# New orders for a hybrid convolution, attention and mixture-of-experts kernel: explicit first and last turns, ten staging slots, smaller first load

**Trace summary.** One profiled execution on the slowest core, in us unless ns is written; L12 is line 12 of the kernel. 1 busy time (PEld: TensorE's weight loads), 2 busy tenths in 40 slices (PEclk: granted clock), 3 DMA queues, 4 the chain that ended last, 5 costly groups with the idle time before them and its releaser, 6 DMA issues.

```text
span 1066.1 us, 20148 instructions
## 1 busy us (share of the span) xinstructions
PE 958.8 (90%) x8240; PEld 858.4 (81%) x8240; DVE 616.8 (58%) x1662; ACT 429.0 (40%) x810; POOL 210.6 (20%) x183
## 2 busy tenths in 40 slices
PE   3737785999999999999989999999989999999898
PEld 2536564989888988988888988988888898988897
DVE  4486536753777447753777447753767447644422
ACT  3513411653246513652246513652246423631322
POOL 1020002011230123011230123011221114011222
PEclk9686896899999999999999999999989999899899
DMA  6210000000100000000100000000000000000000
GB/s 219 89 40 1 1 21 1 1 2 1 31 11 1 1 31 2 11 1 1 32 10 2 1 31 2 11 1 3 29 11 1 2 11 2 10 2 11 10 8 14
DMA packets 14235, 17.87 MB, mean 17 GB/s; under 512 B 1056, under 2 KB 12576, under 8 KB 14144
## 3 DMA queue, kind: packets, MB, share of 16 engines
q1 hardware_dynamic: 14144, 16.58, 4.8%
HBM read 12.38 MB, written 4.19 MB: 16 GB/s over the span
## 4 chain that ended last, share of the span: by engine, by line
PE 77%; ACT 6%; DVE 3%; issue 1%; POOL 1%; POOLq 0%; DVEq 0%; ACTq 0%
PE ring L1294 7%; PE g_ps L493 5%; PE d_ps L493 5%; PE u_ps L493 4%; PE d_ps L495 4%; PE u_ps L494 4%; PE d_ps L494 4%; PE g_ps L495 4%; PE g_ps L494 4%; PE u_ps L495 4%; PE ring L1172 3%; PE num L1200 3%; PE ring L493 3%; PE ring L1405 3%; PE ring L1277 2%; PE ring L494 2%
## 5 line engine op out<-in xcount | busy, mean ns | idle before, releaser
L645 POOL TENSOR_TENSOR hl<-hb,hh 128x512 fp32r<-128x512 f32 x96 | 127.5, 1328 | 551.1 <-ACT hh L787 551.1
L493 PE MATMUL d_ps<-hh,down_h 128*128 128x256 f32 x384 | 115.1, 300 | 19.1 <-POOL hl L645 19.1
L493 PE MATMUL g_ps<-xf_h,gate_h 128*128 128x256 f32 x352 | 111.3, 316 | 0.4 <-DVE hb L1147 0.3
L787 ACT ACTIVATE hh<-hb 128x512 fp32r<-128x512 f32 x96 | 60.4, 629 | 124.5 <-DVE hb L1147 112.6
L495 PE MATMUL d_ps<-hh,down_l 128*128 128x256 f32 x384 | 108.4, 282 | 0.0
L494 PE MATMUL d_ps<-hl,down_h 128*128 128x256 f32 x384 | 108.2, 282 | 0.0
L493 PE MATMUL u_ps<-xf_h,up_h 128*128 128x256 f32 x352 | 101.1, 287 | 0.0
L494 PE MATMUL u_ps<-xf_l,up_h 128*128 128x256 f32 x352 | 101.0, 287 | 0.0
L495 PE MATMUL g_ps<-xf_h,gate_l 128*128 128x256 f32 x352 | 101.0, 287 | 0.0
L495 PE MATMUL u_ps<-xf_h,up_l 128*128 128x256 f32 x352 | 100.8, 286 | 0.0
L494 PE MATMUL g_ps<-xf_l,gate_h 128*128 128x256 f32 x352 | 100.8, 286 | 0.0
(11 more groups left out here) (253 smaller groups left out, 2284.7 us busy)
## 6 DMA issues: line engine op xcount, KB each, us to landing
x_s<-in_x SPq DMA_DIRECT2D x16, 256.0 KB, 2.8
out_x<-kept SPq DMA_DIRECT2D x16, 256.0 KB, 2.2
shared<-in_gateT SPq DMA_DIRECT2D x4, 384.0 KB, 8.3
shared<-in_upT SPq DMA_DIRECT2D x4, 384.0 KB, 3.8
shared<-in_down SPq DMA_DIRECT2D x4, 384.0 KB, 4.1
cheb_s<-in_cheb SPq DMA_DIRECT2D x3, 256.0 KB, 5.2
shared<-in_wqkvT SPq DMA_DIRECT2D x2, 384.0 KB, 6.8
constants<-in_consts SPq DMA_DIRECT2D x1, 417.0 KB, 4.7
```

Of the source, the lines that this page charges most:

```text
L493: eng.matmul(ps, wh, xh, start=start, stop=False, **how)
L645: pool.tensor_tensor(hl[:, j % 2, :], hb, hh[:, j % 2, :].bitcast(F32), ALU.subtract).then_inc(*ffn_pool.mark(f"lo{j}"))
L787: act.activation(hh[:, j % 2, :], hb, ACT.Copy).then_inc(*ffn_act.mark(f"hi{j}"))
```

**Timings so far.**

- median of three executions: 1072.17 us
- the profiled execution's own time: 1067.88 us
- its span in the trace: 1066.1 us
- TensorE (PE) busy: 958.8 us, 90%
- VectorE (DVE) busy: 616.8 us, 58%
- ScalarE (ACT) busy: 429.0 us, 40%
- GpSimd (POOL) busy: 210.6 us, 20%
- mean granted TensorE clock: 0.941 of full speed
- read from and written to HBM: 12.38 MB, 4.19 MB

**Computes.**

```python
# 1. spatial-temporal graph convolution ("conv"), on group-normed x
lhs  = einsum('bnft,n->btf', xn, U1) @ U2;  rhs = einsum('f,bnft->bnt', U3, xn)
E    = softmax(V_e @ sigmoid(lhs @ rhs + b_e))            # 16 x 16 per image
x_tat = einsum('bnfj,bjt->bnft', xn, E)
S    = softmax(V_s @ sigmoid(prod2(x_tat; W1, W2, W3) + b_s))   # 256 x 256 per image
out  = sum over k of einsum('mn,bmn,bmft->bnft', cheb[k], S, xn) @ Theta[k]
y    = relu(res(xn) + conv_1x3(relu(out)))
x1   = layernorm over t of y, * gamma + beta, + x         # "tail"
# 2. causal linear attention, 16 heads of 16, on layer-normed tokens ("attn")
num, den = running sums of phi(k) v, phi(k);  x2 = x1 + (num / den) @ Wo.T + bo
# 3. mixture of experts on layer-normed tokens: top 4 of 16 experts in 2 of 4 groups ("route"),
#    16 experts of width 64 and a shared one of width 512 ("ffn")
out = x2 + (silu(xf @ gate) * (xf @ up) * combine) @ down
```

**Change tried.** The list of steps is laid anew. The opening now covers pairs 0 to 2 up to the place where the repeated body begins, and the closing covers pairs 6 and 7, both with the pair written at each step ("1:gn"); the body is repeated for turns 2 to 6 where it was repeated for turns 1 to 6. Steps of different chains change places; the order within a chain stays as it was. In the opening, gn of the next pair stands ahead of z2 of this one, z2 and z3 of pair 1 stand around the steps nrm2, xn0, xn1 and lg of pair 0, and ffn steps begin behind 2:xg and 0:r2. There are ten staging slots of 768 columns in place of seven of 1024, and the last piece is staged in `kept`. The constants are loaded in two transfers, their first 256 columns ahead of the small parameters, and the waits for them are divided accordingly. Not shown below are the waits that go with that: TensorE waits for `first` at its start, for `small` at M, VectorE for `rest` at xT1, GpSimd for `small` at xb.

```diff
--- before.py
+++ after.py
@@ -89,26 +89,34 @@
 
 
 CHAINS["ffn"] = ffn_steps()
-FIRST = {"conv": "gn", "tail": "xb", "attn": "tok0", "route": "tk0", "ffn": "gu0"}
-AHEAD = {"conv": 1, "tail": 1, "attn": 0, "route": 0, "ffn": -1}
+FIRST = {"conv": "gn", "tail": "xb", "attn": "tok0", "route": "tk0"}
+AHEAD = {"conv": 1, "tail": 1, "attn": 0, "route": 0}
+TURNS = (2, PAIRS - 2)
 
 OPENING = """
-    gn xg xT0 tok0 tok1 nrm M xT1 r4 Y0 xl0 xl1 prod Epre Eexp k0 k1 lg silu v1 Erep q0 v0 kt r3 q1 xb lr dent kv p2
-    rd S00 sp0 rv0 V00 cb S01 sp1 st0 rv1 at0 V01 S10 Y1 V10 st1 r1 o0 o1 S11 tc0 V11 tc1 at1 z1 r2 wo0 wo1 tk0 tk1 z2
-    nrm2 z3 xn0 exp xn1
+    0:gn 0:xg 0:xb 0:xT0 0:M 0:xT1 0:Y0 0:prod 0:Epre 0:Eexp 0:Erep 0:lr 0:p2 0:sp0 0:rv0 0:sp1 0:st0 0:rv1 0:Y1 0:st1
+    0:o0 0:o1 0:tc0 0:tc1 0:z1 1:gn 0:z2 0:z3 1:xg 0:tok0 1:xT0 0:tok1 0:nrm 1:M 1:xT1 1:Y0 0:xl0 0:xl1 1:prod 1:Epre
+    1:Eexp 0:k0 0:k1 1:Erep 0:v1 0:q0 0:v0 0:kt 1:lr 0:q1 1:p2 0:dent 0:kv 0:rd 0:S00 1:sp0 1:rv0 0:V00 0:S01 1:sp1
+    1:st0 1:rv1 0:at0 0:V01 1:Y1 1:st1 1:o0 0:S10 1:o1 1:xb 0:V10 0:S11 1:tc0 0:V11 1:tc1 2:gn 0:at1 1:z1 0:wo0 0:wo1
+    0:tk0 0:tk1 0:nrm2 1:z2 0:xn0 0:xn1 0:lg 1:z3 1:tok0 1:tok1 0:r1 1:nrm 2:xg 0:r2 +1 1:xl0 1:xl1 +1 2:xT0 2:M 0:r3
+    +1 1:k0 1:k1 1:v1 2:xT1 +2 2:Y0 1:q0 1:v0 1:kt 1:q1 +1 2:prod 0:silu +1 0:r4 +1 2:Epre 1:dent 0:cb 1:kv +3 1:rd
+    2:Eexp +2 2:Erep +2 1:S00 +2 2:lr +2 1:V00 2:p2 +1 1:S01 +1 0:exp +1 2:sp0 +1 2:rv0 2:sp1 +1 2:st0 +1 2:rv1 +2
+    1:at0 1:V01 +1 1:S10 +2 2:Y1 +2 2:st1 +2 2:xb 2:o0 2:o1 2:tc0 2:tc1 +2 2:z1 1:V10 1:S11 +1 1:V11 +1 1:at1 2:z2 +1
+    1:wo0 1:wo1 +1 1:tk0 1:tk1 +4 1:nrm2 +1 2:z3 +1 1:xn0 1:xn1 1:exp +1
 """
 
 BODY = """
-    +1 tok0 +1 gn tok1 +1 lg r1 +1 nrm xg r2 +1 xT0 M xl0 xl1 +1 r3 xT1 +1 Y0 k0 k1 +1 v1 q0 v0 kt +1 q1 prod silu +1
-    r4 +1 Epre dent cb kv +1 rd +1 Eexp +1 S00 +1 Erep +1 lr +2 p2 +2 sp0 +2 rv0 sp1 +1 st0 V00 +2 rv1 +1 S01 +2 Y1 +2
-    st1 +3 xb o0 o1 at0 V01 S10 +1 tc0 tc1 V10 z1 +1 S11 +2 V11 at1 +2 z2 wo0 +1 wo1 +3 tk0 tk1 +4 nrm2 z3 +2 xn0 xn1
-    +1 exp
+    +1 tok0 tok1 lg +1 gn nrm +1 r1 +1 xg xT0 r2 +1 M +1 xl0 xl1 xT1 +1 r3 +1 Y0 k0 k1 v1 q0 v0 kt +1 q1 prod silu r4
+    +2 Epre dent cb kv +1 rd +2 Eexp S00 +1 Erep +1 lr +2 p2 +2 sp0 +2 rv0 sp1 +1 st0 V00 +2 rv1 +1 Y1 +2 st1 o0 +2
+    S01 +1 at0 +1 o1 +1 V01 S10 +1 tc0 xb +1 tc1 V10 z1 S11 +2 V11 +3 at1 z2 +1 wo0 wo1 +2 tk0 tk1 +5 nrm2 z3 +1 xn0
+    xn1 +1 exp
 """
 
 CLOSING = """
-    +1 gn o0 tok0 tok1 nrm +2 xT0 st1 lg r1 xl0 xl1 +1 r2 +1 r3 k0 Y1 +1 k1 silu xb z1 v1 +1 rv0 r4 lr +1 q0 z2 v0 kt
-    q1 +3 xg Epre cb sp0 dent kv +1 p2 Erep +2 rd +3 tc0 +1 o1 S00 +1 st0 +2 V00 +1 S01 +1 at0 V01 +1 Eexp Y0 +2 S10
-    +3 sp1 prod V10 +2 S11 +1 rv1 V11 +2 at1 +3 wo0 +1 xT1 +2 wo1 tc1 +3 tk0 tk1 +2 M +1 nrm2 +2 z3 +1 xn0 xn1 exp +1
+    +1 7:tok0 7:tok1 6:lg +1 7:nrm +1 6:r1 +2 7:xl0 7:xl1 +2 6:r2 +1 6:r3 7:k0 7:k1 7:v1 7:q0 7:v0 7:kt 7:q1 6:silu +2
+    6:r4 +1 7:dent 6:cb 7:kv +1 7:rd +2 7:S00 +3 7:V00 +1 7:S01 +4 7:at0 7:V01 7:S10 +3 7:V10 +1 7:S11 +1 7:V11 +5
+    7:at1 +3 7:wo0 +4 7:wo1 +4 7:tk0 7:tk1 +5 7:nrm2 +1 7:xn0 7:xn1 7:exp +2 7:lg +1 7:r1 +2 7:r2 +1 7:r3 +1 7:silu +1
+    7:r4 +4 7:cb +42
 """
 
 
@@ -117,33 +125,27 @@
     return next(c for c in CHAINS if name in CHAINS[c])
 
 
-def body(text):
-
-    flat = []
-    for name in text.split():
-        flat += ["step"] * int(name[1:]) if name[0] == "+" else [name]
-    if "step" not in flat:
-        return flat
-    at = flat.index("lg")
-    slots = [i for i in range(at, len(flat)) if flat[i] == "step"] + [i for i in range(at) if flat[i] == "step"]
-    for i, name in zip(slots, ffn_steps(), strict=True):
-        flat[i] = name
-    return flat
-
-
-FLAT = body(BODY)
-
-
 def program():
 
     out = []
-    for turn in range(-1, PAIRS + 2):
-        flat = body(OPENING if turn < 1 else BODY if turn < PAIRS - 1 else CLOSING)
+    steps = [(p, n) for p in range(PAIRS) for n in ffn_steps()]
+
+    def put(pair, name):
+        if name[0] == "+":
+            n = int(name[1:])
+            out.extend(steps[:n])
+            del steps[:n]
+        else:
+            out.append((pair, name))
+
+    for word in OPENING.split():
+        put(int(word.split(":")[0]) if ":" in word else None, word.split(":")[-1])
+    flat = BODY.split()
+    for turn in range(TURNS[0], TURNS[1] + 1):
         for i, name in enumerate(flat):
-            c = chain_of(name)
-            pair = turn + AHEAD[c] - (FIRST[c] in flat and i < flat.index(FIRST[c]))
-            if 0 <= pair < PAIRS:
-                out.append((pair, name))
+            put(None if name[0] == "+" else turn + AHEAD[chain_of(name)] - (i < flat.index(FIRST[chain_of(name)])), name)
+    for word in CLOSING.split():
+        put(int(word.split(":")[0]) if ":" in word else None, word.split(":")[-1])
     names = [n for c in CHAINS for n in CHAINS[c]]
     assert sorted(out) == sorted((p, n) for p in range(PAIRS) for n in names)
     for c in CHAINS:
@@ -153,12 +155,12 @@
 
 
 PROGRAM = program()
+ORDER = [n for q, n in PROGRAM if q == PAIRS // 2]
 
 
 def in_order(chain, results):
 
-    at = FLAT.index(FIRST[chain])
-    return [r for n in FLAT[at:] + FLAT[:at] if n in CHAINS[chain] for r in results.get(n, "").split()]
+    return [r for n in ORDER if n in CHAINS[chain] for r in results.get(n, "").split()]
 
 
 def chunks_of(j):
@@ -175,8 +177,8 @@
 GROUPS = [f"{b}{lc}" for b in range(2) for lc in range(2)]
 NO_TILE = ["xg", "Eexp", "rv0", "rv1", "nrm", "nrm2", "at0", "at1", "exp", "silu"] + ["V" + g for g in GROUPS] + CHAINS["tail"] + CHAINS["ffn"] + "lg r1 r2 r3 r4 cb".split()
 RING = 4
-SLOTS = 7
-SLOT = 1024
+SLOTS = 10
+SLOT = 768
 
 
 def banks_of(name):
@@ -368,7 +370,7 @@
             return kept[:, p % 3, :, b, :].rearrange("p m (o t) -> p m o t", t=T)
 
 
-        load = {n: sem("load_" + n) for n in ("small", "graph", "blocks")}
+        load = {n: sem("load_" + n) for n in ("first", "small", "rest", "graph", "blocks")}
         x_loaded = sem("x_loaded")
         piece_loaded = [sem(f"piece_loaded{i}") for i in range(SLOTS)]
         piece_high = sem("piece_high")
@@ -533,8 +535,7 @@
         def piece(i):
 
             if i == len(PIECES) - 1:
-                a = SLOT * (i % SLOTS)
-                return shared[0:32, a:a + 1024].rearrange("p (j m) -> p j m", m=P)
+                return kept[0:32, 2].rearrange("p c b l -> p (c b l)").rearrange("p (j m) -> p j m", m=P)
             v = shared[:, SLOT * (i % SLOTS):SLOT * (i % SLOTS) + wide]
             return v.rearrange("p (c n) -> p c n", c=3) if i >= 10 else v
 
@@ -546,8 +547,9 @@
         def _(sp):
             for b in range(2):
                 sp.dma_start(x_s[:, b], x_v[0, b]).then_inc(x_loaded, 16)
-            sp.dma_start(cs[:, :], consts).then_inc(load["small"], 16)
+            sp.dma_start(cs[:, 0:256], consts[:, 0:256]).then_inc(load["first"], 16)
             sp.dma_start(sm[:, :], small).then_inc(load["small"], 16)
+            sp.dma_start(cs[:, 256:], consts[:, 256:]).then_inc(load["rest"], 16)
 
             sp.dma_start(theta_s[:, :, :, :], theta).then_inc(load["blocks"], 16)
             sp.dma_start(residual_s[:, :, :], residual).then_inc(load["blocks"], 16)
@@ -559,7 +561,7 @@
             sp.dma_start(wo_s[:, :, :], woT.rearrange("(c j) k -> j c k", j=P)).then_inc(load["graph"], 16)
             def load_piece(i):
 
-                if i >= SLOTS:
+                if SLOTS <= i < len(PIECES) - 1:
                     before = i - SLOTS
                     sp.wait_ge(piece_low, before + 1)
                 sp.dma_start(piece(i), PIECES[i][0]).then_inc(piece_loaded[i % SLOTS], 16)
@@ -601,8 +603,6 @@
             pool.memset(v_s[:, :, :, :, :], 0.0).then_inc(prep_pool, 1)
             pool.memset(comb[:, :].bitcast(F32), 0.0).then_inc(prep_pool, 1)
             pool.wait_ge(prep_pool, 1)
-            pool.wait_ge(load["small"], 32)
-
             def front(p, name):
                 if name == "gn":
 
...
```

More of the change, by code:

```diff
@@ L611, in front @@
                 if name == "xb":
+                    if p == 0:
+                        pool.wait_ge(load["small"], 16)
                     pool.wait_ge(conv_dve.sem, conv_dve.at(p, "xg3"))
@@ L650, in _ @@
         def _(act):
-            act.wait_ge(load["small"], 32)
+            act.wait_ge(load["small"], 16)
             act.activation(router_h[:, :, :].rearrange("p k e -> p (k e)"), small_at("router"), ACT.Copy).then_inc(prep_act, 1)
@@ L793, in prepare @@
             def prepare():
-                dve.wait_ge(load["small"], 32)
+                dve.wait_ge(load["small"], 16)
+                dve.wait_ge(load["first"], 16)
                 dve.tensor_scalar(ve_h[:, :, :], small_at("ve", T).unsqueeze(1).to_broadcast([T, 4, T]), 0.5, None, ALU.mult).then_inc(prep_dve, 1)
@@ L868, in front @@
                 if name == "xT1":
+                    if p == 0:
+                        dve.wait_ge(load["rest"], 16)
                     for b in range(2):
```

(4 more changed lines are left out.)

**Forecast.** TensorE was taken to bound the kernel wherever ffn steps fill it, chains of waits the first 190 us. Opening 14 us, body 2.5, closing 1, less 1.5, gave 16 us: from 1072 to 1056 us, between 1043 and 1069.

**Effect.** New time over old: 0.9608, so faster.

The changed kernel takes 1030.02 us (median of 4, 1028.82 to 1031.24) beside 1071.76 us for the kernel before: a ratio of 0.9608, with a 95% interval of 0.9551 to 0.9666, or 42 us less. The forecast was 1056 us and at best 1043.

A forecast was written before the change was run, and what follows sets the result against it.

The forecast's parts named there:

- The opening, forecast at 14 us: First 190 us, without ffn steps, where chains of waits bound the kernel: loads, slots and new order together win 14 us.
- The smaller first load and the ten slots: Opening: pair 0's conv weight piece no longer waits for a slot, 3 us; smaller first load, about 1 us at the start.
- Order: Opening: z2, z3 and gn of pair 2 moved, 7 us; gn of pair 1, 1 us; scores between o0 and o1, 2 us.
- The 1.5 us taken off for gn of pair 2 waiting for its input: A deduction of 1.5 us from the gain, for gn of pair 2 moved earlier and waiting for its input.
- The body, forecast at half a microsecond in each of five turns: Repeated turns with ffn steps: the new order wins half a microsecond in each of five turns, 2.5 us.
- those 4.3 us: Steady body turn: TensorE busy 115.7 of 120 us, so 4.3 us a turn is all a new order can win.
- one stretch of 120 us at 0.99: The steady stretch from which the prediction read TensorE's busy time, 115.7 us, and its clock, 0.99.
- The closing, forecast at 1 us: End of the kernel, after the repeated body: the new order wins 1 us.

**Why the prediction was wrong.**

The forecast was 16 us less, 1056 us; the kernel took 42 us less, 1030.0 us. The direction and the opening's total came out, the body and the closing were far too small. The main cause of the 42 us, with half of them, is the head of each turn, and the forecast had next to nothing for it. There the last down product of one pair's ffn (dn11) stood ahead of the logits of the next, and TensorE waited 2.4 us for GpSimd's low part (hl) once a turn. The changed order puts the logits into that time and gn's product behind. In the kernel before, with dn11, gn and the last output step put behind the logits at the seven heads (gn at the five that have it there) and nothing else changed, the kernel took 1049.2 us beside 1069.6 us: 20.4 us less (the interval of the ratio is some 4 us to either side), half of the gain, and its five body turns took 588.5 us, as in the changed kernel (588.0). With the old body in the changed kernel it took 1048.1 us, 18.1 us more (some 5 us to either side).

- **The opening, forecast at 14 us: 15.0 us in the traces.** The total came out partly by luck, as the split was off. The smaller first load and the ten slots were given 4 us, and the first tc product did begin 4.5 us earlier (57.1 us instead of 61.6), with the 9.6 us wait for the weight piece gone. Order (z2 behind the norm's shift, gn earlier, scores between o0 and o1) was given 10 us; with the old opening put back the kernel lost 5.3 us. The rest up to 15.0 us is loads, slots and the gap of the first turn head, and no run divides these. The 1.5 us taken off for gn of pair 2 waiting for its input weren't needed: its row at 146.50 us shows no wait, and TensorE's wait of 3.5 us for its statistics went.
- **The body, forecast at half a microsecond in each of five turns, 2.5 us: 17.1 us, 3.4 us a turn on average.** Two steps failed. The forecast read how long TensorE is idle in a turn (4.3 us) but not on what it waits, and took half a microsecond of it without a reason. One wait of 2.4 us, on hl from GpSimd, made over half of it, with 24 ready logits products behind it; three of the turns gained 2.0 to 2.4 us, which is that wait. And it took those 4.3 us for all that an order can win, which holds only if busy time is fixed. It isn't: the other two turns gained 5.8 and 4.8 us, 3.5 to 4.2 us of each in busy time, and with dn11 put back ahead of the logits in the changed kernel, which took 1066.0 us, the same 8240 products were busy 962.3 us instead of 943.5, as much as the added idle time of 18.9 us.
- **The clock of a steady turn was read from one stretch of 120 us at 0.99.** Two of the five turns ran at 0.96, which that stretch doesn't show, and shared over 120 us a small dip is hardly seen. In stretches of 10 us the kernel before shows one behind the gap of every turn, 0.90 and 0.93 in one turn, 0.68 and 0.81 in another:

```profile
540.00:550.00 10.00, 7.61 (x60) 7.37 (x58) 7.67 (x36) 1.79 (x5) 3.29 (x3) 0.90 0.08 26
550.00:560.00 10.00, 9.33 (x92) 8.78 (x91) 8.89 (x48) 6.60 (x13) 1.30 (x1) 0.93 0.01 2
...
780.00:790.00 10.00, 7.60 (x41) 7.55 (x41) 5.45 (x26) 1.02 (x3) 3.30 (x3) 0.68 0.08 26
790.00:800.00 10.00, 10.00 (x66) 9.75 (x67) 8.15 (x37) 6.62 (x12) 0.65 (x1) 0.81 0.01 2
```

  The page "TensorE: Matmul & The Clock Gate" of the Trainium skill, Part 1, says that "the default state is throttled, and activity releases the throttle". The trace agrees in part: each of these dips follows a place where TensorE had stood still for 2.4 us, but the changed kernel has dips to 0.83 in stretches of 10 us with no such wait before them, in fewer of its turns.
- **The closing, forecast at 1 us: 7.0 us in the traces,** 3.3 of them idle time and 3.7 busy time. With the old closing in the changed kernel it took 1042.5 us, 12.4 us more, and TensorE waited for hl three times, 7.1 us in all, where the changed kernel waits once, 2.0 us. The closing's list starts with the head of turn 7, which is part of why the run lost more than the 7.0 us. With the three steps moved in the kernel before, its closing still took 148.1 us, where the old one took 149.7 and the changed one 142.7, so most of this gain comes from other moves in the list. Which of them wasn't tried.

The three parts put back one by one cost 5.3, 18.1 and 12.4 us, 35.8 in all. The 5.9 us left of the 41.7 fit the loads and slots, which weren't run alone; with some 5 us of uncertainty on the body's part the fit is loose.

**What to carry to other kernels.**

Where one engine is busy 96% of a steady turn, look up the single wait that makes up its idle time, and what stands behind it in that engine's order with its inputs ready; a loop multiplies the answer by its turns. Don't price a wait of TensorE by its length alone: over all places at which dn11 was put back, 18.9 us of idle time came with 18.8 us of lower clock. From turn to turn that price varied widely: the same 2.4 us came with 0.1 to 0.5 us of busy time in three turns and with 3.5 to 4.2 us in two. Move everything that belongs to the place: with the logits pulled ahead but gn's product left in front, TensorE waited 3.3 us for VectorE's statistics instead of 2.4 us for the low part, and the kernel took 1077.2 us, 0.4% longer than before the edit.

**What the runs showed of the hardware.**

The price of the clock isn't the same for the same gap. The kernel before had turns of 119.7 and 119.8 us at 0.99 and turns of 122.5 and 123.3 us at 0.96, each with a gap of 2.3 to 2.4 us; the same body in the changed kernel had four turns of 122.9 to 123.1 us at 0.96. The logits show both levels of the clock (2.4 and 1.2 GHz). At 544.76 us of the kernel before they start 0.11 us apart, in its turn with the clock of 0.68 they start 0.21 us apart:

```profile
785.55 0.36 PE L494 MATMUL num<-router_l,xf_h 128*128 128x16 f32 x1
785.76 0.36 PE L495 MATMUL num<-router_h,xf_l 128*128 128x16 f32 x1
```

A dip also came without any gap. The changed kernel shows three at its seven turn heads, with no wait of TensorE in the stretch that leads up to them; one of them:

```profile
520.00:530.00 10.00, 10.00 (x75) 9.86 (x74) 8.07 (x34) 5.15 (x10) 4.29 (x4) 0.83 0.03 8
```

The others lie between 290 and 300 us (0.83) and between 870 and 890 us (0.90 and 0.93). What sets apart the turns that dip from those that don't stays open. With the gap and without it the 24 small products of the logits (128 rows by 16) stand at the same place, and no run moves them away from there, so that they have a part in the dips isn't ruled out.
